# The second layer's routing: order of weight chunks, row marks and lists on VectorE, ScalarE and GpSimd

### Which function is being tuned?

```python
x = x + 0.5 * _L0_ffn_ref(_layernorm(x, axis=-1), gate_up_proj, down_proj, router_w)
x = x + _L0_attn_ref(_layernorm(x, axis=-1), w_qkv, w_out, b_out)
x = x + 0.5 * _L0_ffn_ref(_layernorm(x, axis=-1), gate_up_proj, down_proj, router_w)
# _L0_ffn_ref: 8 experts, width 512, hidden 352
logits = h @ router_w.T
probs = jax.nn.softmax(logits.astype(jnp.float32), axis=-1)
vals, idx = lax.top_k(probs, 2)
vals = vals / vals.sum(axis=-1, keepdims=True)
# for each expert, weighted by its share in combine
gate, up = jnp.split(h @ gup.T, 2, axis=-1)
y = jax.nn.silu(gate) * up @ dp.T
```

### What was edited?

ScalarE splits chunks 0 and 1 of the second expert's gate and up weights ahead of `normalize`, and chunks 2 and 3 behind it. GpSimd no longer waits for `first_marked` before its chunk. VectorE makes its chunk 1 ahead of its wait for the prefix sums, marks the second expert's rows right behind the first's places, reads list 0 before it takes in the first block's rows, and then goes on with list 1, marks 2 and 3, the logits less their maximum (`shift`), chunks 2 and 3, lists 2 and 3. In `split_gu(GU_BASE[1] + 1, ...)` VectorE leaves chunk 0 out.

```diff
@@ GpSimd
-            pool.wait_ge(first_marked, 1)
             lower(GU_BASE[1] + 1, GU_COLS, 0, gu_first_done)
@@ ScalarE
             std(slice(0, QT))
+            split_gu(GU_BASE[1] + 1, range(0, 2))
             normalize(2 * TT, groups_done[0], range(QT))
-            split_gu(GU_BASE[1] + 1)
+            split_gu(GU_BASE[1] + 1, range(2, GU_CHUNKS))
             front(blocks.plain[1][0])
@@ VectorE, route(m)
+                if m:
+                    split_gu(GU_BASE[1] + 1, range(0, 2))
                 dve.wait_ge(prefix_full, m + 1)
...
                 mark_rows(m, 0)
                 if m:
                     place_rows(m, slice(1, NE))
+                    mark_rows(m, 1)
                 link(v.tensor_copy(counts_f[:], totals))
...
+                list_rows(m, 0)
                 if m:
-                    split_gu(GU_BASE[1] + 1, range(0, 2))
                     front(blocks.plain[m][0])
-                list_rows(m, 0)
-                if m == 0:
+                    list_rows(m, 1)
+                    for e in range(2, FIRST_LISTS[m]):
+                        mark_rows(m, e)
+                    shift(ts, m)
+                    split_gu(GU_BASE[1] + 1, range(2, GU_CHUNKS))
+                    for e in range(2, FIRST_LISTS[m]):
+                        list_rows(m, e)
+                else:
                     place_rows(m, slice(1, NE))
-                for e in range(1, FIRST_LISTS[m]):
-                    mark_rows(m, e)
-                    if e >= 2:
-                        list_rows(m, e - 1)
+                    mark_rows(m, 1)
+                    shift(ts, m)
+                    list_rows(m, 1)
+                    split_gu(0)
+
+            def shift(ts, m):
...
-                list_rows(m, FIRST_LISTS[m] - 1)
-                split_gu(GU_BASE[1] + 1, range(2, GU_CHUNKS)) if m else split_gu(0)
```

More of the change, by code:

```diff
@@ L1387, in route @@
                                      counts_f[:].unsqueeze(2).to_broadcast([P, NE, KB]), ALU.is_ge))
+                list_rows(m, 0)
                 if m:
-                    split_gu(GU_BASE[1] + 1, range(0, 2))
                     front(blocks.plain[m][0])
-                list_rows(m, 0)
-                if m == 0:
-                    place_rows(m, slice(1, NE))
-                for e in range(1, FIRST_LISTS[m]):
-                    mark_rows(m, e)
-                    if e >= 2:
-                        list_rows(m, e - 1)
-                link(v.tensor_reduce(top[:, ts, :], logits[:, ts, :], AX.X, ALU.max))
[L1400 to L1405, removed]
-                list_rows(m, FIRST_LISTS[m] - 1)
-                split_gu(GU_BASE[1] + 1, range(2, GU_CHUNKS)) if m else split_gu(0)
+                    list_rows(m, 1)
[6 more added lines that the diff above has]
+                else:
+                    place_rows(m, slice(1, NE))
+                    mark_rows(m, 1)
[3 more added lines that the diff above has]
+            def shift(ts, m):
+                link(v.tensor_reduce(top[:, ts, :], logits[:, ts, :], AX.X, ALU.max))
+                link(v.tensor_tensor(shifted[:, ts, :], logits[:, ts, :], top[:, ts, :].to_broadcast([P, TILES[m], NE]), ALU.subtract))
+                v.tensor_tensor(shifted[:, ts, :], shifted[:, ts, :], ln[:, 4, ts].unsqueeze(2).to_broadcast([P, TILES[m], NE]),
+                                ALU.mult).then_inc(shifted_ready, 1)
             def place_rows(m, es):
```

### Where does the old version spend its time?

How to read it: one execution, slowest core, us unless ns; L and a number is a source line. 1 busy time by engine, 2 the same in 40 slices (tenths; PEclk the granted TensorE clock), 3 DMA queues, 4 the chain that set the end, 5 groups by cost and what they waited for, 6 DMA issues and landing times.

```text
span 444.4 us, 7881 instructions; the slowest of 8 cores (434.0 to 444.4 us)
## 1 busy us (share of the span) xinstructions
PE 400.4 (90%) x2871; PEld 313.8 (71%) x2871; DVE 309.5 (70%) x713; ACT 225.3 (51%) x367; POOL 109.4 (25%) x123
## 2 busy tenths in 40 slices
PE   3869999999999899999997898998988875999994
PEld 3669898898897796687684655665554575886862
DVE  3785667665663668998736396798999784476646
ACT  1863555555553655256543456346477152474720
POOL 0031335334337020000010033252447113042100
PEclk9997999999999999999998999999999988799998
DMA  7946685575585343826304722123930643999221
GB/s 215 312 171 182 211 249 175 194 251 178 185 258 171 150 150 97 262 69 176 87 27 110 207 64 54 42 61 82 318 111 1 215 165 78 231 313 290 106 99 70
DMA packets 23026, 70.98 MB, mean 160 GB/s; under 512 B 4851, under 2 KB 7411, under 8 KB 20418
## 3 DMA queue, kind: packets, MB, share of 16 engines
q1 hardware_dynamic: 18770, 58.65, 42.3%
q0 software_dynamic: 4208, 11.72, 9.2%
HBM read 53.91 MB, written 9.44 MB: 143 GB/s over the span
## 4 chain that ended last, share of the span: by engine, by line
PE 70%; DVE 12%; DMA 7%; issue 4%; ACT 3%; SPq 2%; POOL 1%; DVEq 0%; POOLq 0%; ACTq 0%
PE ps L1888 31%; PE ps L2076 8%; DMA rows<-h_rows,token_row 5%; PE ps L2300 5%; PE ps L2132 4%; PE ps L2329 3%; PE ps L2263 3%; PE ps L2006 3%; DVE block_max L1737 2%; PE ps L2314 2%; PE ps L1899 2%; PE ps L1905 2%; SPq L621 1%; PE ps L2271 1%; PE ps L2101 1%
## 5 line engine op out<-in xcount | busy, mean ns | idle before, releaser
L1289 DVE TENSOR_TENSOR gu_lo<-gu_raw,gu_hi 128x704 fp32r<-128x704 f32 (+1 forms) x67 | 55.9, 862 | 28.9 <-ACT gu_hi L952 24.5
L830 POOL DMA_INDIRECT rows<-h_rows,token_row x31 | 36.0, 1160 | 88.3 <-DVE result_row L1436 79.7
L952 ACT ACTIVATE gu_hi<-gu_raw 128x704 fp32r<-128x704 f32 (+1 forms) x68 | 49.6, 755 | 2.3 <-issue 2.3
L1737 DVE TENSOR_REDUCE block_max<-ps 128x4 f32<-128x512 f32 x64 | 42.1, 686 | 12.1 <-PE ps L2263 11.6
L1251 ACT ACTIVATE pair<-ps 128x1024 f32<-128x1024 f32 x32 | 32.7, 1022 | 22.0 <-PE ps L2314 21.6
L932 POOL TENSOR_TENSOR x_sb<-x_sb,block_weight 128x256 f32<-128x256 f32 x27 | 20.5, 760 | 74.0 <-DVE block_weight L1780 73.5
L840 POOL DMA_INDIRECT y_rows<-y_sb,result_row x20 | 20.3, 1014 | 69.5 <-ACT y_sb L1055 67.1
L2076 PE MATMUL ps<-dn_hi,actsT 128*128 128x512 f32 (+3 forms) x102 | 35.8, 408 | 0.0
L1888 PE MATMUL ps<-rowsT_hi,gu_hi 128*128 128x288 f32 (+1 forms) x192 | 35.1, 304 | 0.4 <-issue 0.4
L1888 PE MATMUL ps<-rowsT_hi,gu_lo 128*128 128x288 f32 (+1 forms) x192 | 33.5, 295 | 1.0 <-issue 1.0
L2263 PE MATMUL ps<-kst,qst 96*128 96x512 f32 x64 | 27.8, 460 | 6.7 <-DVE block_max L1737 3.8
(11 more groups left out here) (227 smaller groups left out, 900.5 us busy)
## 6 DMA issues: line engine op xcount, KB each, us to landing
gu_raw<-w_gu SPq DMA_DIRECT2D x14, 1408.0 KB
dn_raw<-w_dn SPq DMA_DIRECT2D x12, 768.0 KB, 5.8
pair<-y_rows SPq DMA_DIRECT2D x10, 512.0 KB, 4.7
kst<-kT_hi SPq DMA_DIRECT2D x62, 64.0 KB, 2.0
gu_raw<-w_attn SPq DMA_DIRECT2D x3, 1024.0 KB
dn_more<-w_dn SPq DMA_DIRECT2D x4, 768.0 KB, 15.4
x_sb<-w_gu SPq DMA_DIRECT2D x2, 1408.0 KB, 12.5
x_sb<-x SPq DMA_DIRECT2D x4, 512.0 KB, 7.2
```

Of the source, the lines that this page charges most:

```text
L830: nc.gpsimd.indirect_dma_start(out=rows[0:rows_of_block, slot, :], out_offset=None, in_=h_rows, in_offset=bass.IndirectOffsetOnAxis(ap=tok ...
L952: nc.scalar.activation(gu_hi[:, j % 2, cols], gu_raw[place][:, cols], ACT.Copy).then_inc(gu_hi_done, 1)
L1289: v.tensor_tensor(gu_lo[:, j % 2, cols], gu_raw[raw_place(j)[0]][:, cols], gu_hi[:, j % 2, cols].bitcast(F32), ALU.subtract).then_inc(gu_l ...
L1737: v.tensor_reduce(block_max[:, q, half * HALF_BLOCKS:(half + 1) * HALF_BLOCKS, h], bank.rearrange("p (j k) -> p j k", k=P), AX.X, ALU.max) ...
```

### How fast was the old version?

| | us |
|---|---|
| median of 3 runs | 448.55 (445.91 to 449.19) |
| the profiled execution's own time | 446.26 |
| its span (core 6, the slowest; the others from 434.0) | 444.4 |
| PE busy | 400.4 (90%) |
| DVE busy | 309.5 (70%) |
| ACT busy | 225.3 (51%) |
| POOL busy | 109.4 (25%) |
| chain that ended last: PE, DVE, DMA | 70%, 12%, 7% |

### Did it help?

New time over old: 1.0127, so slower.

The changed kernel takes 453.15 us (median of 5 runs), the kernel before 448.98 us in runs on the same chip. The ratio is 1.0127, 95% interval 1.0089 to 1.0165: 1.3% slower. One of the five runs (461.91 us) was in a slower state, with a granted clock of 0.89 to 0.91 on the four cores of one die, and all ratios leave such runs out; the medians as given are 4.2 us apart. The profiled execution took 455.36 us, with a span of 453.5 us on core 7, the slowest (446.26 and 444.4 us before, so the two traces are further apart than the medians).

A forecast was written before the change was run, and what follows sets the result against it. TensorE's wait for the third expert's gather was taken as the bound: 2.3 us earlier, less 1 to 2 us behind the load, leaves some 1 us; plus 0.5 us from loads ending sooner, 1.5 us gained: 447.0 us, between 441.0 and 450.5.

The forecast's parts named there:

- The kernel's end follows the third expert's gather: Second layer's routing: TensorE idles 4.00 us until that gather lands, then is busy; gain is about what it lands earlier.
- The load will be issued ahead of the gather; behind it the gather takes 1 to 2 us more: 1,408 KB load issued about 368, ahead of the third expert's gather, whose 6.86 us to TensorE's start grows 1 to 2.
- the strongest way to the other side: Third expert's gather takes 12 us in the 1,408 KB load's traffic, and the kernel takes 451.5 us.
- The third expert's gather is issued 2.3 us sooner: Second layer's routing: third expert's gather, issued at 371.15 before, was taken to come 2.3 us earlier.
- Without its wait for the first marks GpSimd's subtraction no longer stalls VectorE: 1.4 us less: GpSimd's subtraction runs some 5 us earlier, beside comparisons expected not to stall; VectorE's 1.59 us conversion shortens: about 1.4 us less.
- the 1.9 us that was taken for the first gate products: Second layer: subtraction, chunks and second expert's marks together start the first expert's gate products about 1.9 us earlier.
- VectorE's chunk fills a wait: 0 to 0.1 us: Second layer's routing: ScalarE's two early chunks fill one wait and VectorE's chunk another, about 0 to 0.1 us.
- The second expert's marks, made earlier, start its table up to 1.46 us sooner: VectorE's routing chain: marking the second expert's rows earlier lets its table start up to 1.46 us sooner.
- A shorter idle time keeps the clock up: First expert's gate products: granted clock, mean 0.72 before, may stay higher after less idle time, worth up to another us.

### Why was the prediction wrong?

The forecast was 447.0 us (441.0 to 450.5); the kernel took 453.15 us. The main cause of the loss is that the 1,408 KB weight load, with two of 768 KB behind it, is now issued 0.57 us ahead of the gather of the third expert's rows, where it was 2.2 us behind. The rows reach TensorE 9.0 to 13.0 us after the gather's issue instead of 3.7 to 6.9, and TensorE waits 6.1 to 8.6 us on every core instead of 0 to 4.0. TensorE also waits longer for the second expert's rows, 0.6 to 4.7 us instead of 0 to 1.05; with the load held until the third expert's rows had landed it was 0.6 to 2.6, so the load is a part of that and not all of it. Issuing the load only when the third expert's rows had landed took the loss away (ratio 1.0007, 0.9969 to 1.0044, against 1.0127 for the change); putting the two weight chunks ahead of the two lists in the kernel before, and nothing else, gave the whole loss (1.0138). The chunks are the last to read the buffer that this load fills, so VectorE's order sets when it is issued.

- *The kernel's end follows the third expert's gather.* Right in the main. Its rows came 6.5 us later and the cores ended 5.7 us later (medians, from the end of attention on). From the rows to the end it was 66.3 us before and 66.5 with the change, and 64.8 to 68.5 in the kernels of the experiments, so it follows within some 2 us.
- *The load will be issued ahead of the gather; behind it the gather takes 1 to 2 us more.* The order was foreseen, and this is the step that failed: the term was mis-sized. It measured 5 to 7 us more (9.0 to 13.0 against 3.7 to 6.9, medians 11.2 and 4.4). No row stood behind the 1 to 2 us: they were put on a gather that was issued 2.2 us ahead of the load. The trace before had a better row, in the chain of waits of core 6 (start, duration), in a stretch where the DMA engines were 92% busy:

```profile
398.28 12.60 DMA rows<-h_rows,token_row
410.88 0.04 issue
410.92 0.66 PE ps L2006 x4
```

  I had put that case, 12 us and 451.5 us, as the strongest way to the other side, but not in the sum. The Trainium skill (DMA: Bandwidth & Descriptors, Queues, rings and completion order) says that a DMA engine takes turns among its queues and changes only between packets; by that rule a gather has a share beside a load and no precedence, and the lengthened gathers agree with it, though no run here shows the turns themselves.
- *The third expert's gather is issued 2.3 us sooner.* The second term that failed: it was issued 0.3 us later (medians 18.8 and 18.5). The next points take its parts; those that were named (1.4, 0 to 0.1 and up to 1.46 us) do not add up to the 1.9 us that was taken for the first gate products either.
- *Without its wait for the first marks GpSimd's subtraction no longer stalls VectorE: 1.4 us less.* Wrong. The subtraction did leave the conversion (0.17 us instead of 1.59) but stalled a tiny operation of the normalization (1.66 instead of 0.16). I had looked for its new neighbours among the comparisons; ScalarE's chunk was ready just when the normalization's chain ran. Gain 0 at this step, and the normalization's factors come 6.15 instead of 4.64 us behind the end of attention. With GpSimd's wait back the kernel took 451.40 us (ratio 1.0071), so this seems to cost something beside the main cause, though the intervals (1.0030 to 1.0112, and 1.0089 to 1.0165 for the change) overlap. How much alone is open: with the load out of the way and the subtraction still early the time was that of before, and a kernel with the load held behind the landing and GpSimd's wait put back was not run.
- *VectorE's chunk fills a wait: 0 to 0.1 us.* True for the core I read, which waited 0.84 us there, and for two others. On the other five there was no such wait, and the chunk put about 0.8 us on the chain: the first marks started at 7.56 us before and at 9.87 after, of which 1.51 is the stall.
- *The second expert's marks, made earlier, start its table up to 1.46 us sooner.* Right by itself: from the first table to the second it took 2.9 us before and 1.3 us after on most cores. It only paid back what the two points above had cost. The first expert's gate products started at a median of 15.0 us instead of 14.5, not 1.9 us earlier.
- *A shorter idle time keeps the clock up.* Mixed. The gate products ran at a granted clock of 1.00, before at 0.50 to 1.00 (2.0 us until the next tables, before 2.6 to 3.4 on seven of eight cores). But with the later marks TensorE was idle for 2.5 to 4.3 us between the end of attention and the products that bring the first expert's rows, before for 1.4 to 2.0. On six cores these products ran at a mean granted clock of 0.50 to 0.71 and took 2.8 to 3.75 us instead of 2.02; on two, with 3.0 us of idle time, the clock was 1.00 and they took 2.02.

### What carries over to other kernels?

When work that frees a buffer is moved ahead, ask which load it releases and which small latency-bound transfer that load will then share the DMA engines with. Size that transfer by rows of it in full traffic, not by its time on quiet engines, and order the load behind the landing of the transfer and not merely behind its issue. Taking away a wait that seems idle can move a collision rather than end it: look for what runs at the new time. And read an idle gap on all cores before filling it.

### What did the runs show of the hardware that was not expected?

- A load that is issued 0.07 to 0.09 us behind an indirect gather delays it as much as one issued ahead (8.7 to 13.6 us from the gather's issue to the use of its rows); 1.75 us behind it still mostly spares it (4.0 to 7.0 us on seven cores, 9.6 on one), and behind its landing it takes 3.6 to 5.9 us. GpSimd's own instruction for the gather lasts 0.98 us in all of them. The packets of the DMA queues show that the order of the issues is not that of the transfers. With the load held only behind the fourth list, on core 1 (timeline, then the only DMA packets from 365.97 to 369.44 us, with MB and share of the 16 engines; q1 is the queue of SyncE's loads):

```profile
364.98 0.98 POOL L831 DMA_INDIRECT rows<-h_rows,token_row  x1 [1.41 <-DVE result_row L1443]
365.06 0.33 SPq L662 DMA_DIRECT2D gu_raw<-w_gu  x1
373.65 1.11 PE L2013 MATMUL ps<-const,rows 128*128 128x128 f32 x4 [6.70 <-DMA rows<-h_rows,token_row]
```

```profile
q1 hardware_dynamic: 106, 1.19, 93.9%
```

  The load's first packet starts 0.94 us after its issue and the gather's only 4.5 us after its own; in between only packets of q1 run. On the other seven cores of that run the load's first packet is ahead of the gather's too. With the load held until the rows had landed, the gather's first packet started 1.66 to 1.74 us after its issue on six cores. So a lead of 0.08 us is none; why the gather's packets then wait for some 3 us more is not shown.
- A VectorE operation on 128x2 elements took 1.66 us beside a GpSimd subtraction of 1.68 us that had started 0.03 us sooner; the same operation takes 0.16 us alone.
